# A new order of weight loads and gate products in the head of a Perceiver block, and dense numbers in TensorE's first fillers

## The chip, the cores and the metric

The kernel runs on the 8 NeuronCores of one Trainium2 chip. The batch of 32 is split, four sequences to a core; every core loads all weights and none talks to another. The metric is the device time of the slowest core in microseconds, lower is better.

## The reference

x is [32, 32, 1024], float32 throughout. Three blocks follow one another, each added to x:

```
a  = LN(x);  q = a Wq^T;  k, v = split(ctx[:, :32] Wkv^T);  16 heads, causal
x1 = x  + softmax(q k^T / 8) v Wout^T
x2 = x1 + SSM(LN(x1))           # complex diagonal recurrence, 128 states, 32 tokens, + D * input
z  = LN(x2)
thought = (z[last token] * in_gamma + in_beta) agg_w + agg_b      # one row per sequence
4 times: thought += gelu(LN(thought) d1_w + d1_b) d2_w + d2_b     # d1: 1024x4096, d2: 4096x1024
gate = sigmoid(x2 gate_w + gate_b)                                # 1024x1024, all tokens
out  = x2 + LN(x2 + gate * (thought bc_w + bc_b))
```

The diff touches how the weights come in for the last block, when the gate product is made, and TensorE's first instructions.

## The kernel before, in words

A core holds 4 x 32 = 128 token rows on the partitions. The head computes attention (bank by bank: K, Q, scores, V, output projection), the recurrence (five doubling steps on VectorE), then x2 and z. From there four rows per core go through the agg product (L899) and four feed-forward steps.

A step has 64 pieces of weights of 128x1024 float32 (512 KB): h = 0 to 31 are d1, h = 32 to 63 are d2. A d1 piece is four matmuls side by side in TensorE's column groups (L958), a d2 piece likewise four (L940, `d2_product`). SBUF has 54 slots of one piece. 50 of the pieces are resident (loaded once, in step 0); 14 are streamed in each step through a ring of 4 slots: h = 0, 5, 10, 14, 19, 23, 28, 32, 37, 42, 46, 51, 55, 60. The n-th use of the ring is "turn n"; turns 0 to 13 belong to step 0.

Nearly all loads are issued by SyncE, one after another in an order written by hand. A wait of SyncE therefore holds every load behind it. `load_resident(r)` (L317) waits until the slot is free of what the head kept in it; `load_through_ring(turn)` (L324) waits for x2 (turn 0) or until TensorE has used the piece four turns earlier (`used`). The slots from R_FREE = 15 on hold the head's weights first: Wk, Wv, Wout, B, C, then eight slots R_ACT (x, v, scores, probabilities, oT and so on, later the gate weights), a row slot, z, Wq (later agg), and zT.

```
for r in range(R_ACT):                # 31 residents
    load_resident(r)
for turn in range(RING): load_through_ring(turn)
for k in range(KD): sp.dma_start(gate_slot[k], gate_w[:, k]).then_inc(gate_in[k], 16)
for r in range(R_ACT, AHEAD):         # wait for gate product r - R_ACT
    load_resident(r)
```

After that come the remaining residents in the order of use, between ring turns. TensorE does the whole gate product (L923: eight pieces of gate weights, two matmuls of 128x512 each) after the agg product and ahead of the first d1 piece. While VectorE and others work, TensorE multiplies fillers (`keep_warm`, L782); the first three use a tile of zeros, `warm`. In the d2 half of step 0 a filler follows each piece from h = 48 on.

Of the kernel before, what the change touches and what calls it, by code (L numbers as in the profile page):

```python
# [6 lines left out]
I32 = mybir.dt.int32  # L7
ALU = mybir.AluOpType
# [4 lines left out]
P = 128  # L13
# [33 lines left out]
def build(nc, x, ctxT_d, wkT_d, wvT_d, wqT_d, woT_d, bT_d, cT_d, nu_log, theta_log, Dskip,  # L47
# [18 lines left out]
    with ExitStack() as ctx:  # L66
# [80 lines left out]
        R_WO = R_WV + KL  # L147
        R_B = R_WO + KD
        R_C = R_B + 2
        R_ACT = R_C + 2  # L150
        R_ROWS = R_ACT + 8
        R_Z = R_ROWS + 1
        R_WQ = R_Z + 1
        R_ZT = R_WQ + KD
        assert R_ZT == RES - 1
        wkT = shaped(slots(R_WK, KL), k=KL, n=D)
        wvT = shaped(slots(R_WV, KL), k=KL, n=D)
# [26 lines left out]
        hT = shaped(slots(R_ROWS)[:, D - 2 * P:D], c=2, b=NB, t=SQ)  # L184
        z = slots(R_Z)
        warm = oT.rearrange("p k t -> p (k t)")[:, 0:BANK]
        skip_row = z[:, 0:BANK]
        xc, xcT, kT, qT = (slots(RES + i) for i in range(4))
        x1n, x1nT, xd, x1 = xc, shaped(xcT, k=KD, t=P), kT, qT
# [31 lines left out]
        row_par_in, turned_in, gate_row_in = sem("row_par_in"), sem("turned_in"), sem("gate_row_in")  # L221
        bc_row_in, bc_row_zero = sem("bc_row_in"), sem("bc_row_zero")
        agg_in = [sem(f"agg_in{q}") for q in range(4)]
        AHEAD = R_Z - 2
        IN_FLIGHT = 16
        LATER_BEHIND = {4: 1, 5: 1, 8: 1, 12: 1}
        res_in = [sem(f"res_in{r}") for r in range(IN_FLIGHT)]
# [1 line left out]
        bc_in = [sem(f"bc_in{q}") for q in range(KD)]  # L229
        beta_in, gamma_in, out_done = sem("beta_in"), sem("gamma_in"), sem("out_done")  # L230
        gamma_spread, beta_added = sem("gamma_spread"), sem("beta_added")
        warm_ready = sem("warm_ready")
        ones_ready, skip_full, skip_ready = sem("ones_ready"), sem("skip_full"), sem("skip_ready")

        consts, par_zero, probs_zero, state_zero, c_negated = (
# [48 lines left out]
        def _(sp):  # L284
# [39 lines left out]
                sp.dma_start(slots(RES + turn % RING), ffn_w[through_ring[turn][1]]).then_inc(ring_in[turn % RING], 16)  # L324


            for r in range(R_ACT):
                load_resident(r)
            for turn in range(RING):
                load_through_ring(turn)  # L330
            for k in range(KD):
                sp.dma_start(gate_slot[k], gate_w[:, k]).then_inc(gate_in[k], 16)
            for r in range(R_ACT, AHEAD):
                load_resident(r)
            r = AHEAD
            for turn in range(RING, STREAMED):
                while r < RES and resident[r] < through_ring[turn][1]:
                    load_resident(r)
                    r += 1
                load_through_ring(turn)  # L340
# [31 lines left out]
        @block.gpsimd  # L372
        def _(pool):
            chain = Count(pool_chain)

            def then(instruction):
                pool.wait_ge(pool_chain, chain.one(instruction))

            def where_zero(ap, base, pattern, fill=1.0):
                return nc.gpsimd.affine_select(out=ap, in_=ap, compare_op=ALU.not_equal, fill=fill, base=base,  # L380
                                               pattern=pattern, channel_multiplier=1)


            then(nc.gpsimd.memset(ident, 0.0))
            where_zero(ident, 0, [[-1, P]]).then_inc(consts, 1)
            then(nc.gpsimd.memset(power, -0.5))
            then(nc.gpsimd.memset(half, 0.5))
            nc.gpsimd.memset(ones, 1.0).then_inc(ones_ready, 1)
            nc.gpsimd.memset(row_par, 0.0).then_inc(par_zero, 1)
            quad = shaped(probsT[:, 0, :], j=NB, k=SQ)  # L390
            then(nc.gpsimd.memset(quad, 0.0))
            then(nc.gpsimd.affine_select(out=quad, in_=quad, compare_op=ALU.is_ge, fill=MASKED, base=0,
                                         pattern=[[-SQ, NB], [-1, SQ]], channel_multiplier=1))
            for j in range(NB):
                then(nc.gpsimd.tensor_copy(causal[32 * j:32 * j + 32, :], quad[32 * j:32 * j + 32, j, :]))
            nc.gpsimd.memset(probsT, 0.0).then_inc(probs_zero, 1)
            for s in state:
                nc.gpsimd.memset(s, 0.0).then_inc(state_zero, 1)
            then(nc.gpsimd.memset(row_pick, 0.0))
            where_zero(row_pick[:, 0:NB], 1 - SQ, [[-SQ, NB]]).then_inc(consts, 1)  # L400
            pool.wait_ge(consts, 2)

            def power_of(dst, src, exponent):
                return nc.gpsimd.tensor_tensor(dst, src, exponent, ALU.pow)  # L404


            turns = [0]

            def deviation(dst, variance=veps, exponent=power):
                turns[0] += 1  # L410
                pool.wait_ge(var_in, turns[0])
                power_of(dst, variance, exponent).then_inc(var_out, 1)

            deviation(score_scale)

            pool.wait_ge(gam_in, 1)
            power_of(gam, ssm[:, 12:13], half).then_inc(gam_ready, 1)
            pool.wait_ge(c_in, 16)
            nc.gpsimd.tensor_scalar(cT[:, 1, :], cT[:, 1, :], -1.0, None, ALU.mult).then_inc(c_negated, 1)

            deviation(rstd)
            pool.wait_ge(skip_ready, 2)
            pool.wait_ge(x1n_ready, 2)
            nc.gpsimd.tensor_tensor(xd, x1n, dskip, ALU.mult).then_inc(xd_half, 1)
            pool.wait_ge(xd_half, 1)
            nc.gpsimd.tensor_tensor(xd, xd, x1, ALU.add).then_inc(xd_ready, 1)


            deviation(zscale)
            for n in range(1 + STEPS):  # L430
                deviation(rows_rstd, rows_veps, power.broadcast_to([P, NB]))


            pool.wait_ge(used, used_to(LAST, END_H - 1))
            nc.gpsimd.memset(bc_row, 0.0).then_inc(bc_row_zero, 1)
            then(nc.gpsimd.memset(spread, 0.0))
            for j in range(QUARTERS):
                ins = where_zero(shaped(spread, q=NB, s=SQ), -32 * j, [[-1, NB], [0, SQ]], 0.5)
                then(ins) if j < QUARTERS - 1 else ins.then_inc(spread_ready, 1)

            deviation(rstd)
# [62 lines left out]
        def _(dve):  # L504
# [30 lines left out]
            col = [ssm[:, i:i + 1] for i in range(20)]  # L535


            nc.vector.memset(warm, 0.0).then_inc(warm_ready, 1)
            dve.wait_ge(x_loaded, 16)
            token_stats(halves(x_in))  # L540
            ts(xc, x_in, mv[:, 0:1], None, ALU.subtract).then_inc(xc_ready, 1)
# [227 lines left out]
        def _(pe):  # L769
# [9 lines left out]
            def keep_warm(count, unused=bank(7), moving=warm):  # L779

                for _ in range(count):
                    nc.tensor.matmul(unused, ident, moving[:, 0:unused.shape[1]], start=True, stop=True)  # L782

            pe.wait_ge(warm_ready, 1)
            pe.wait_ge(consts, 1)
            keep_warm(3)

            pe.wait_ge(xc_ready, 1)
            for n in range(2):
                turn(bank(n), blocks_of(xc, *range(4 * n, 4 * n + 4))).then_inc(xcT_full, 1)  # L790

            pe.wait_ge(ctx_in, 16)
            pe.wait_ge(wk_in, 16)
# [123 lines left out]

            row_stats(1)

            for k in range(KD):  # L920
                pe.wait_ge(gate_in[k], 16)
                for n in range(2):
                    last = nc.tensor.matmul(bank(GATE + n), zT[:, k, :], gate_slot[k][:, n * BANK:(n + 1) * BANK],  # L923
                                            start=False, stop=(k == KD - 1))
                last.then_inc(gate_full, 1)
# [10 lines left out]
            def d2_product(h, out, cols, start, stop):  # L936
# [4 lines left out]
                                            piece_of(step, h)[:, n * W4 + cols.start:n * W4 + cols.stop], start=start, stop=stop)  # L941
                return last

            D2 = CHUNKS * PER
            SPLIT_FROM = HALVES - SPLIT - 1
            for step in range(STEPS):
                through = WITH if step == 0 else NB
                for h in range(SPLIT_FROM):
# [12 lines left out]
                    else:  # L961
                        if at == 0:
                            pe.wait_ge(hidT_ready, CHUNKS * step + i + 1)
                        last = d2_product(h, row_bank, slice(0, W4), h == D2, False)
                    last.then_inc(used, 1)
                    if step and h == PER // 2 + 1:
                        row_stats(step + 1)
                    if step == 0 and h >= D2 + PER:
# [110 lines left out]
```

## Time and profile before

| | us |
|---|---|
| median of 2 runs | 287.84 (287.69 to 287.99) |
| the profiled execution | 289.35 |
| its span, slowest core (core 4) | 287.5 |
| spans of the eight cores | 281.4 to 287.5 |
| TensorE matmul busy in the span | 230.7 (80%) |
| queue of loads (q1), share of 16 engines | 87.9% |
| read from memory | 81.50 MB |

All rows below are of core 4 where no other is named. Times in rows count from the start of the span. The span is the slowest core's; the execution's time has about 2 us around it.

### The profile page before, as it was taken

To read this page: it belongs to the slowest core of one execution; us is meant where nothing else is said; L and a number is where in the kernel's file an instruction comes from. 1 tells how busy PE (TensorE), PEld (TensorE's weight loads), DVE (VectorE), ACT (ScalarE), POOL (GpSimd) and SP (SyncE) were. 2 spreads that over 40 slices of the span, in tenths; PEclk is the share of its full clock that TensorE was granted. 3 is DMA by queue.
4 is the path that set the end of the run, shared out by engine and by line. 5 is a ranking of instruction groups with operands and counts; after the bars stand their busy time and mean duration, and the time that the engine had idled before them with its cause. 6 is when DMAs were issued, how large, how long until landed. Compare 5 with 4: busy or idle time off the path is not lost.

```text
span 287.5 us, 5460 instructions; the slowest of 8 cores (281.4 to 287.5 us)
## 1 busy us (share of the span) xinstructions
PE 230.7 (80%) x2440; PEld 108.2 (38%) x2440; DVE 70.7 (25%) x230; ACT 18.3 (6%) x35; POOL 23.1 (8%) x40
## 2 busy tenths in 40 slices
PE   7799848988739600599999874999999998989970
PEld 2699523437304200243234231323452344214620
DVE  3145370052664310000110000331033103301135
ACT  1141110003001000000000000000000000002001
POOL 8100003006001010000000000010001000120000
PEclk9799966999975755589999999699999999999995
DMA  6999999999999999999799999668877886999911
GB/s 187 294 342 328 336 309 340 329 339 336 333 333 333 308 316 320 326 334 303 258 272 295 320 339 342 183 173 283 286 231 246 291 273 198 275 320 336 352 63 73
DMA packets 20982, 82.36 MB, mean 286 GB/s; under 512 B 2744, under 2 KB 2888, under 8 KB 18912
## 3 DMA queue, kind: packets, MB, share of 16 engines
q1 hardware_dynamic: 20668, 82.02, 87.9%
q8 instruction: 19, 0.31, 0.5%
q10 hardware_dynamic: 292, 0.01, 0.1%
q14 instruction: 3, 0.02, 0.0%
HBM read 81.50 MB, written 0.52 MB: 285 GB/s over the span
## 4 chain that ended last, share of the span: by engine, by line
PE 41%; SPq 24%; DMA 23%; issue 10%; POOL 1%; DVE 0%; POOLq 0%; DVEq 0%
SPq L317 21%; PE ps L958 17%; DMA mem<-in_ffn_w_dram 13%; PE ps L940 11%; DMA mem<-in_gate_w_dram 7%; PE ps L923 6%; PE ps L806 5%; DMA mem<-in_WkT_dram 3%; SPq L324 2%; PE ps L796 2%; SPq L305 1%; POOL mem L380 0%; PE ps L893 0%; DVE mem L766 0%; DVEq L66 0%
## 5 line engine op out<-in xcount | busy, mean ns | idle before, releaser
L940 PE MATMUL ps<-mem 128*4 128x256 f32 (+1 forms) x1216 | 60.3, 351 | 7.5 <-DMA mem<-in_ffn_w_dram 7.3
L958 PE MATMUL ps<-mem 128*4 128x512 f32 (+1 forms) x512 | 58.9, 605 | 1.4 <-DMA mem<-in_ffn_w_dram 1.2
L940 PEld LDWEIGHTS ps<-mem 128*4 128x4 f32 x1216 | 31.3, 88 | 37.4 <-DMA mem<-in_ffn_w_dram 13.0
L923 PE MATMUL ps<-mem 128*128 128x512 f32 x32 | 16.8, 692 | 18.4 <-DMA mem<-in_gate_w_dram 18.4
L958 PEld LDWEIGHTS ps<-mem 128*4 128x4 f32 (+1 forms) x512 | 13.4, 89 | 42.4 <-issue 38.5
L404 POOL TENSOR_TENSOR mem<-mem 128x1 f32<-128x1 f32 (+1 forms) x10 | 7.8, 785 | 226.3 <-DVE mem L655 159.8
L782 PE MATMUL ps<-mem 128*128 128x256 f32 (+1 forms) x54 | 24.1, 559 | 2.4 <-POOL mem L380 1.6
L670 DVE STREAM_TRANSPOSE mem<-ps 128x512 f32<-128x512 f32 x8 | 5.7, 717 | 69.1 <-PE ps L958 69.1
L923 PEld LDWEIGHTS ps<-mem 128*128 128x128 f32 x32 | 7.1, 225 | 27.5 <-DMA mem<-in_gate_w_dram 18.6
L722 DVE SCALAR_TENSOR_TENSOR mem<-ps,mem 128x128 f32<-128x128 f32 x4 | 1.3, 336 | 65.1 <-PE ps L940 65.1
L854 PE MATMUL ps<-mem 128*128 128x512 f32 x32 | 16.1, 668 | 0.8 <-DVE mem L605 0.8
L782 PEld LDWEIGHTS ps<-mem 128*128 128x128 f32 x54 | 9.6, 204 | 14.1 <-issue 10.9
L806 PE MATMUL ps<-mem 128*128 128x128 f32 x128 | 14.5, 275 | 0.0
L806 PEld LDWEIGHTS ps<-mem 128*128 128x128 f32 x128 | 14.4, 192 | 0.0
L493 ACT ACTIVATE mem<-mem 128x64 f32<-128x64 f32 x8 | 2.0, 256 | 169.5 <-DVE mem L738 108.5
L899 PE MATMUL ps<-mem 128*4 128x256 f32 x128 | 10.1, 472 | 1.2 <-DMA mem<-in_bc_w_dram 0.9
L854 PEld LDWEIGHTS ps<-mem 128*128 128x128 f32 x32 | 6.8, 216 | 9.5 <-issue 8.5
L446 ACT ACTIVATE mem<-ps 128x512 f32<-128x512 f32 (+1 forms) x11 | 6.9, 633 | 53.2 <-PE ps L773 40.6
L796 PE MATMUL ps<-mem 128*128 128x128 f32 x32 | 5.4, 350 | 2.0 <-DMA mem<-in_WkT_dram 2.0
L899 PEld LDWEIGHTS ps<-mem 128*4 128x4 f32 x128 | 3.5, 101 | 8.4 <-issue 3.3
L796 PEld LDWEIGHTS ps<-mem 128*128 128x128 f32 x32 | 5.3, 263 | 2.2 <-issue 2.2
L653 DVE BATCH_NORM_AGGREGATE mem<-ps 128x2 f32<-128x24 f32 x20 | 3.2, 221 | 11.3 <-PE ps L893 11.3
(146 smaller groups left out, 134.8 us busy)
## 6 DMA issues: line engine op xcount, KB each, us to landing
mem<-in_ffn_w_dram SPq DMA_DIRECT2D x106, 512.0 KB, 8.7
mem<-in_WqT_dram SPq DMA_DIRECT2D x4, 1024.0 KB, 15.1
mem<-in_WoT_dram SPq DMA_DIRECT2D x4, 1024.0 KB, 28.4
mem<-in_agg_w_dram SPq DMA_DIRECT2D x4, 1024.0 KB, 23.2
mem<-in_gate_w_dram SPq DMA_DIRECT2D x8, 512.0 KB, 20.0
mem<-in_bc_w_dram SPq DMA_DIRECT2D x8, 512.0 KB, 8.8
mem<-in_WkT_dram SPq DMA_DIRECT2D x1, 1024.0 KB, 8.8
mem<-in_WvT_dram SPq DMA_DIRECT2D x1, 1024.0 KB, 22.3
```

The costliest lines, as they stand in the source:

```text
L317: sp.dma_start(slots(r), ffn_w[resident[r]]).then_inc(res_in[r % IN_FLIGHT], 16)
L324: sp.dma_start(slots(RES + turn % RING), ffn_w[through_ring[turn][1]]).then_inc(ring_in[turn % RING], 16)
L404: return nc.gpsimd.tensor_tensor(dst, src, exponent, ALU.pow)
L446: return nc.scalar.activation(dst, src, ACT.Copy)
L782: nc.tensor.matmul(unused, ident, moving[:, 0:unused.shape[1]], start=True, stop=True)
L796: last = nc.tensor.matmul(bank(2 + c // 4)[:, c % 4 * P:(c % 4 + 1) * P], wkT[:, k, c * P:(c + 1) * P], ctxT[:, k, :], start=(k == 0), sto ...
L806: last = nc.tensor.matmul(bank(4 + c // 4)[:, c % 4 * P:(c % 4 + 1) * P], wqT[:, c // 2, k, c % 2 * P:(c % 2 + 1) * P], xcT[:, k, :], star ...
L854: last = nc.tensor.matmul(bank(6 + n), oT[:, k, :], woT[:, k, n * BANK:(n + 1) * BANK], start=(k == 0), stop=(k == KD - 1))
L899: last = nc.tensor.matmul(bank_of[32 * j:32 * j + NB, :], turned[:, k, 0:NB], weights[:, j * W4:(j + 1) * W4], start=(k == 0), stop=(k == ...
L923: last = nc.tensor.matmul(bank(GATE + n), zT[:, k, :], gate_slot[k][:, n * BANK:(n + 1) * BANK], start=False, stop=(k == KD - 1))
L940: last = nc.tensor.matmul(out[32 * n:32 * n + NB, :], hidT[i][:, at, :], piece_of(step, h)[:, n * W4 + cols.start:n * W4 + cols.stop], sta ...
L958: last = nc.tensor.matmul(hid_bank(step, i)[32 * j:32 * j + through, :], tT[:, k, 0:through], piece_of(step, h)[:, j % 2 * H4:(j % 2 + 1) ...
```

## The change

The head's slots are laid out anew: the eight slots R_ACT move behind the Wq slots, so they are the last but one to be taken by residents. SyncE now issues 24 residents, then ring turns 0 to 3, then residents 24 to 26, then the eight gate weights with ring turns 4 to 7 between them, then the rest in the order of use. TensorE makes gate product k behind d1 piece h = 14 + 2k of step 0. The tile `warm` is filled by a GpSimd iota and a VectorE multiplication by 0.7390851 rather than with zeros; the first fillers are four products of warm with warm, without waiting for the identity, and three more stand behind the first transposes.

```diff
-        R_ACT = R_C + 2
-        R_ROWS = R_ACT + 8
+        R_ROWS = R_C + 2
         R_Z = R_ROWS + 1
         R_WQ = R_Z + 1
-        R_ZT = R_WQ + KD
+        R_ACT = R_WQ + KD
+        R_ZT = R_ACT + 8
+        counts = oT.rearrange("p k t -> p (k t)")[:, BANK:2 * BANK].bitcast(I32)
-        AHEAD = R_Z - 2
+        RING_BEHIND = R_WO + 5
+        GATE_FROM, GATE_EVERY = 14, 2
...
-            for r in range(R_ACT):
+            for r in range(RING_BEHIND):
                 load_resident(r)
             for turn in range(RING):
                 load_through_ring(turn)
+            for r in range(RING_BEHIND, R_B):
+                load_resident(r)
             for k in range(KD):
                 sp.dma_start(gate_slot[k], gate_w[:, k]).then_inc(gate_in[k], 16)
-            for r in range(R_ACT, AHEAD):
-                load_resident(r)
-            r = AHEAD
-            for turn in range(RING, STREAMED):
+                if k % 2:
+                    load_through_ring(RING + k // 2)
+            r = R_B
+            for turn in range(RING + KD // 2, STREAMED):
                 while r < RES and resident[r] < through_ring[turn][1]:
...
+            nc.gpsimd.iota(counts, pattern=[[1, BANK]], base=1, channel_multiplier=517).then_inc(counted, 1)
             then(nc.gpsimd.memset(ident, 0.0))
...
-            nc.vector.memset(warm, 0.0).then_inc(warm_ready, 1)
+            dve.wait_ge(counted, 1)
+            nc.vector.tensor_scalar(warm, counts, 0.7390851, None, ALU.mult).then_inc(warm_ready, 1)
...
+            def keep_hot(count):
+                for _ in range(count):
+                    nc.tensor.matmul(bank(7), warm[:, 0:P], warm, start=True, stop=True)
             pe.wait_ge(warm_ready, 1)
+            keep_hot(4)
             pe.wait_ge(consts, 1)
-            keep_warm(3)
             pe.wait_ge(xc_ready, 1)
             for n in range(2):
                 turn(bank(n), blocks_of(xc, *range(4 * n, 4 * n + 4))).then_inc(xcT_full, 1)
+            keep_hot(3)
...
-            for k in range(KD):
+            def gate_product(k):
                 pe.wait_ge(gate_in[k], 16)
                 for n in range(2):
                     last = nc.tensor.matmul(bank(GATE + n), zT[:, k, :], gate_slot[k][:, n * BANK:(n + 1) * BANK],
...
+            gate_behind = [GATE_FROM + GATE_EVERY * k for k in range(KD)]
...
                     last.then_inc(used, 1)
+                    if step == 0 and h in gate_behind:
+                        gate_product(gate_behind.index(h))
```

## Rows read from the trace of the kernel before

**Rows 1.** The chain that ended last, shares of the span by line.

```profile
SPq L317 21%; PE ps L958 17%; DMA mem<-in_ffn_w_dram 13%; PE ps L940 11%; DMA mem<-in_gate_w_dram 7%; PE ps L923 6%; PE ps L806 5%; DMA mem<-in_WkT_dram 3%; SPq L324 2%; PE ps L796 2%; SPq L305 1%; POOL mem L380 0%; PE ps L893 0%; DVE mem L766 0%; DVEq L66 0%
```

**Rows 2.** Stretches: start:end, length, busy us (instructions), clock, DMA share, GB/s.

```profile
61.00:81.00 20.00, 16.59 (x66) 9.11 (x66) 10.32 (x25) 2.71 (x5) 5.26 (x3) 1.00 0.99 331
81.00:100.00 19.00, 12.03 (x88) 5.22 (x88) 8.29 (x29) 1.19 (x2) 1.57 (x2) 0.64 1.00 326
100.00:118.00 18.00, 0.00 (x0) 0.00 (x0) 1.79 (x12) 0.00 (x0) 1.01 (x1) 0.50 1.00 319
118.00:135.00 17.00, 16.92 (x36) 7.20 (x40) 0.00 (x0) 0.00 (x0) 0.00 (x0) 0.83 0.99 323
135.00:149.00 14.00, 14.00 (x137) 3.62 (x132) 1.17 (x5) 0.26 (x1) 0.00 (x0) 1.00 0.87 272
149.00:156.00 7.00, 7.00 (x132) 3.38 (x124) 1.05 (x4) 0.26 (x1) 0.00 (x0) 1.00 0.98 276
156.00:165.00 9.00, 7.78 (x66) 2.74 (x62) 0.00 (x0) 0.00 (x0) 0.00 (x0) 1.00 1.01 317
165.00:180.00 15.00, 9.66 (x97) 3.74 (x100) 0.00 (x0) 0.00 (x0) 0.00 (x0) 0.95 0.99 339
180.00:198.00 18.00, 18.00 (x182) 5.31 (x174) 5.33 (x21) 0.26 (x1) 1.01 (x1) 0.85 0.68 215
```

**Rows 3.** The chain that ended last, in order of time: start, us, what.

```profile
80.14 1.47 SPq L317
...
118.08 16.82 PE ps L923 x32
134.90 13.85 PE ps L958 x128
...
159.64 19.96 DMA mem<-in_ffn_w_dram
```

**Rows 4.** SyncE's waits in the whole span: us in total, times, longest.

```profile
SPq L317 <- PE ps L923: 19.9, 7, 11.4
...
SPq L305 <- PE ps L806: 9.1, 1, 9.1
```

**Rows 5.** Loads issued in 90:120, 136:150, whole span: KB, median us to landing.

```profile
mem<-in_ffn_w_dram SPq DMA_DIRECT2D x5, 512.0 KB, 19.3
...
mem<-in_ffn_w_dram SPq DMA_DIRECT2D x10, 512.0 KB, 5.4
...
mem<-in_CT_dram SPq DMA_DIRECT2D x1, 1024.0 KB, 27.7
```

**Rows 6.** TensorE in order of time: core 4 (three rows), then core 1.

```profile
1.62 5.46 PE L782 MATMUL ps<-mem 128*128 128x512 f32 x6 [1.62 <-POOL mem L380]
...
10.60 5.44 PE L796 MATMUL ps<-mem 128*128 128x128 f32 x32 [2.03 <-DMA mem<-in_WkT_dram]
...
61.28 2.84 PE L782 MATMUL ps<-mem 128*128 128x512 f32 x6 [0.78 <-DVE mem L610]
...
10.15 3.81 PE L796 MATMUL ps<-mem 128*128 128x128 f32 x32 [1.40 <-DMA mem<-in_WkT_dram]
```

**Rows 7.** GpSimd and VectorE in order of time, 0 to 12 us.

```profile
1.89 0.53 POOL L389 MEMSET mem<- 128x512 f32 x1
...
4.89 1.29 DVE L528 BATCH_NORM_STATS2 mem<-mem 128x6 f32<-128x512 f32 x2 [3.49 <-DMA mem<-in_x_dram]
```

**Rows 8.** VectorE in order of time, 60 to 136 us.

```profile
80.44 0.70 DVE L637 TENSOR_TENSOR ps<-mem,ps 128x512 f32<-128x512 f32 x1 [0.92 <-PE ps L877]
...
102.20 0.19 DVE L680 TENSOR_TENSOR mem<-mem 128x32 f32<-128x32 f32 x1
```

**Rows 9.** Stretches during the agg products.

```profile
94.00:96.00 2.00, 2.00 (x24) 0.63 (x20) 0.00 (x0) 0.00 (x0) 0.00 (x0) 0.50 1.07 299
96.00:98.00 2.00, 1.51 (x24) 0.46 (x16) 0.35 (x1) 0.00 (x0) 0.00 (x0) 0.88 0.91 301
```

**Rows 10.** The stretch 135:156 on core 0, then on core 1.

```profile
135.00:156.00 21.00, 21.00 (x265) 7.13 (x258) 2.23 (x8) 0.51 (x2) 0.00 (x0) 1.00 0.88 274
...
135.00:156.00 21.00, 21.00 (x255) 8.01 (x248) 2.23 (x8) 0.52 (x2) 0.00 (x0) 1.00 0.93 304
```

More of the change, by code:

```diff
@@ L231, in build @@
         gamma_spread, beta_added = sem("gamma_spread"), sem("beta_added")
-        warm_ready = sem("warm_ready")
+        warm_ready, counted = sem("warm_ready"), sem("counted")
         ones_ready, skip_full, skip_ready = sem("ones_ready"), sem("skip_full"), sem("skip_ready")
```

## The prediction, made before the changed kernel was run

> **What bounds the kernel now.** I read the chain that ended last first [rows 1]: its largest parts are the queue of loads (SyncE waiting to issue, L317) and transfers of feed-forward and gate weights. So I went to the table of stretches [rows 2]. The reader is to see two regimes there. Up to 135 us the 16 DMA engines are 99 to 100% busy at 319 to 331 GB/s and TensorE is often idle (0.00 us busy in 100:118). From 180 us on TensorE is busy all the time and DMA is at 68%. The border is the landing of the last resident weight of step 0: issued at 159.64, landed at 179.60 [rows 3]. From there steps 1 to 3 and the tail follow, which the diff does not touch. So the question is when that last piece lands.
>
> Between gate weight 0 (landed just before 118.08, where its product starts [rows 3]) and that landing lie two weak stretches: 135:149 with 272 GB/s at 87% busy, 149:156 with 276 GB/s [rows 2]. What came before them is in SyncE's waits [rows 4]: it stood 19.9 us over seven waits, 11.4 in the longest, for gate products (residents 31 to 37 go into the gate weights' slots). The queue ran short: a load issued in 136:150 landed after 5.4 us, one issued in 90:120 after 19.3 us [rows 5]. The depth of the queue at issue, in us, is my measure below.
>
> **The order of loads, counted in pieces.** Every piece of the feed-forward and gate weights is 0.524 MB, at 326 GB/s (81:100 [rows 2]) 1.6 us. Step 0 needs 72 of them: 50 residents, 14 streamed, 8 gate. Nothing is added or removed, so what can change is only idle or weak DMA time. Before, gate weight 0 is number 36 (31 residents and 4 ring pieces ahead) and landed at 118.0. A queue without gaps therefore lands number n at 118.0 + 1.6 x (n - 36) in either order. In the new order 24 residents go first, then ring pieces 0 to 3 (25 to 28), residents 24 to 26, gate 0 and 1 (32, 33), turn 4 (34), gates 2, 3, turn 5 (37), gates 4, 5, turn 6 (40), gates 6, 7, turn 7 (43), residents 27, 28, turn 8 (46), four residents, turn 9 (51), three, turn 10 (55), and so on.
>
> **Moved: ring pieces 0 to 3, seven places earlier.** SyncE comes to turn 0 where it issued resident 24, at 80.14 [rows 3]. Turn 0 waits for x2_ready, two additions at L637, the last from 80.44 for 0.70, so 81.1 [rows 8]. SyncE waits 1 us plus whatever the head is late. Queued behind it are all loads, but a queue of 19 us stands [rows 5]: nothing on the path. Ring 0, number 25, lands at 100.4; the rows are ready for the first d1 product when L680 ends at 102.4 [rows 8]. So the first d1 product starts at 102.4 where it started at 134.90 [rows 3].
>
> **Moved: the gate products.** 16.82 us [rows 3] leave the place ahead of d1 and go into d1 (after h = 14, 16, ..., 28). TensorE's work is the same, 16.82 + 13.85 = 30.7 us; it now starts at 102.4, not at 118.08. By itself this gives nothing: d2 can't end before its last piece has landed. It pays only through what it frees, below.
>
> **Added waits of SyncE on `used`.** Turns 4 to 7 stand between gate loads; all later loads are queued behind them. Turn 4 needs the product of h = 0, at 102.4 + 0.9 = 103.3; SyncE is there when number 33 is issued, 81.1 + 8 x 1.6 = 94. Number 33 lands at 113.2, so 10 us of queue are left when it goes on. Turns 5 and 6 follow at d1's pace. A d1 piece is 13.85 / 32 = 0.43 us at clock 1.00, 0.87 at 0.50. A gate product is 16.82 / 8 = 2.10 us at a mean clock of 0.83 [rows 2, 3], so 1.75 us at 1.00 and 3.5 at 0.50. TensorE starts at 0.50, which 100:118 has with an idle TensorE [rows 2]. The agg products, four columns each, began at 91 and had 0.50 in 94:96 and 0.88 in 96:98 [rows 9], so they ran some 5 us until the clock rose; I take the same here and add half of it, 2.6 us. h = 14 is then done at 102.4 + 2.6 + 15 x 0.43 = 111.5, and gate 0 (number 32) is there at 111.6. Turn 8 needs h = 19: 111.5 + 3 x 1.75 + 5 x 0.43 = 119; the last load issued before it (number 45) lands at 132.4, 13 us in hand. Turn 9 needs h = 23, about 124, against 140.4 for number 50. Turn 10 needs h = 28: 102.4 + 2.6 + 29 x 0.43 + 7 x 1.75 = 129.8, against 146.8 for number 54, 17 us in hand. The long stalls of 118 to 136 are gone, and no new one empties the queue. What is late next is the DMA itself.
>
> **The sum.** The stretches from 118 to 180 moved 323 x 17 + 272 x 14 + 276 x 7 + 317 x 9 + 339 x 15 = 19.17 MB in 62 us [rows 2]. At a rate with a full queue they take 19.17 / 0.328 = 58.4 us; 328 is the mean of 331, 319, 323 and 339 GB/s, the full-queue stretches. Gain 3.6 us. With 319 it is 60.1 us (gain 1.9), with 339 56.5 us (gain 5.5). The Trainium skill (HBM Reference, Specifications) gives about 358 GB/s as a core's share when both cores of a pair load; by that page the estimate would be 53.5 us and a gain of 8.5, but no stretch here reaches it.
>
> **The head's fillers.** One iota of 128x512 on GpSimd ahead of the identity: the nearest row is a memset of that shape, 0.53 us [rows 7], the low end; I allow twice that, since it computes what it writes. VectorE then waits for it, but its next work waits for x at 4.89, so that is covered. TensorE: three zero fillers took 5.46 us at the start and 2.84 us at 61 [rows 6], so 1.82 each at the low clock and 0.95 at the full one. Four of them from about 2.4 on end between 6.2 and 9.7; the transposes (1.1 to 1.3 us) started at 7.26. Three more follow, 2.8 to 5.5 us, where TensorE otherwise waited for the k weights until 10.60. The K products took 5.44 us here and 3.81 on core 1 [rows 6]. So they end at the earliest at 7.3 + 1.1 + 2.8 + 3.8 = 15.0, at the latest at 9.7 + 1.3 + 5.5 + 5.4 = 21.9, likely at 9.7 + 1.1 + 2.8 + 3.8 = 17.4, against 16.04: 1.0 earlier to 5.9 later, likely 1.4 later. I cost this at nothing. SyncE stood 9.1 us for the q products [rows 4] while the load issued ahead of that wait took 27.7 us to land [rows 5], so 18 us of queue remained; and turn 4 has the 10 us above. Each us beyond 10 would count in full.
>
> **Rivals.** (a) The weak stretch is not SyncE's. 149:156 had 98% busy engines and still 276 GB/s [rows 2], and core 1 had 304 GB/s in 135:156 where core 0 had 274 [rows 10]: the shared memory may give less to the even cores whatever the queue is. Against it: 100:118 gave 319 to all with a full queue. If half to all of the loss stays, the gain is 0 to 1.8 us: 287. (b) More is gained: rate 339, and step 1 begins at full clock (180:198 has 0.85, 18 x 0.15 = 2.7 us). 287.84 - 5.5 - 2.7 = 279.6, with half of the second 281.0. (c) Slower: TensorE stays at half clock from 102.4 on, because d1 uses few columns. Then h = 28 comes at 102.4 + 29 x 0.87 + 7 x 3.5 = 152.1, and turn 10 goes out 5.3 us after the queue ran dry at 146.8; with 1 us for the weak restart the sum is 3.6 - 6.3 = -2.7, so 290.5. It decides once h = 28 is later than 146.8. Against it: the four-column agg products raised it [rows 9]. (d) The dense fillers leave TensorE with a reduced clock for long. At the mean of 180:198, 0.85, the 80 us of steps 1 to 3 would cost 80 x 0.15 / 0.85 = 14 us: 302 with nothing gained. Against it: real data ran at 1.00 on this core in 61:81 [rows 2]. The Trainium skill (TensorE: Matmul & The Clock Gate, Part 1, the peak-current limiter) says that dense matmuls on three cores of a die lower the clock to 13/16 while zeros don't; the dense products of 61:81 speak against it here.
>
> **How the numbers follow.** The profiled execution took 289.35 us at a span of 287.5; the runs' median is 287.84, 1.5 us less, and I take the difference from the median: 287.84 - 3.6 = 284.2 us (span near 283.9). Core 4 is the slowest and the other even cores have the same dip (core 0 [rows 10]), so the maximum moves with it. Chances: forecast 0.62 (282.3 to 285.9), (a) 0.13, (b) 0.11, (c) 0.11, (d) 0.03. The range leaves out (d), most of (c) and half of (b): 281.0 to 287.9. A measurement of this kernel tells about 2% from no change, 282.1 to 293.6. Faster: (b) and the edge of the forecast, 0.16; slower: (d), 0.03; within: 0.81.
>
> **What would show it.** Right: the first d1 product at 102 to 105, gate products between 111 and 135 with hardly a wait for gate weights; SyncE's waits for gate products gone; 320 GB/s or more in every stretch from 118 to 175; the last resident piece landing near 176 and steps 1 to 3 as long as before. Wrong: DMA below 95% busy after turn 8 to 11 (c), 276 GB/s with a full queue (a), a clock of neither 0.5 nor 1.0 (d), or K products so late that turn 4 goes out after 113.

## The result, and the profile after

The changed kernel takes 294.66 us (median of 11 runs, 292.79 to 295.92), the kernel before beside it 288.44 us (10 runs). The ratio is 1.0219, interval 1.0189 to 1.0249. Forecast were 284.2 us and 281.0 to 287.9: the sign was wrong. The ratio leaves out executions in which one die lags, and of the kernel before three of ten went out so, while the changed kernel has no execution without a lagging pair of cores.

The cores say at once that this is not one slowdown of all. The profiled execution of the changed kernel, by core:

```profile
core 0: 291.9 us, clock 0.852
core 1: 288.3 us, clock 0.845
core 2: 281.3 us, clock 0.916
core 3: 279.1 us, clock 0.925
core 4: 280.9 us, clock 0.923
```

Cores 0 and 1 have a lower mean clock and the longest spans; core 4, 287.5 us before, now takes 280.9. Stretches of core 0 (first block) and of core 4 (second); the last columns are clock, DMA share and GB/s:

```profile
61.00:67.00 6.00, 4.98 (x24) 2.95 (x25) 3.17 (x7) 0.60 (x1) 3.11 (x3) 1.00 1.01 330
68.00:82.00 14.00, 12.23 (x35) 5.54 (x33) 7.36 (x18) 2.11 (x4) 1.16 (x1) 0.84 0.99 327
70.00:71.00 1.00, 1.00 (x4) 0.46 (x3) 0.63 (x2) 0.98 (x3) 0.00 (x0) 0.87 1.08 352
118.00:135.00 17.00, 17.00 (x61) 4.51 (x60) 0.00 (x0) 0.00 (x0) 0.00 (x0) 0.81 1.00 333
180.00:212.00 32.00, 32.00 (x422) 12.20 (x414) 4.71 (x20) 0.51 (x2) 1.01 (x1) 0.81 0.72 215
212.00:227.00 15.00, 15.00 (x123) 3.52 (x118) 4.48 (x18) 0.26 (x1) 1.01 (x1) 0.81 0.66 210
228.00:244.00 16.00, 15.72 (x320) 7.95 (x313) 2.37 (x8) 0.26 (x1) 0.00 (x0) 0.98 0.80 245
229.00:230.00 1.00, 1.00 (x20) 0.36 (x16) 0.11 (x1) 0.00 (x0) 0.00 (x0) 0.89 0.60 90
```

```profile
68.00:82.00 14.00, 9.34 (x25) 3.88 (x23) 8.55 (x21) 2.11 (x4) 0.59 (x2) 1.00 1.00 328
118.00:135.00 17.00, 17.00 (x90) 4.70 (x90) 0.01 (x1) 0.00 (x0) 0.00 (x0) 1.00 0.99 326
180.00:205.00 25.00, 25.00 (x398) 10.63 (x394) 4.12 (x16) 0.51 (x2) 1.01 (x1) 1.00 0.85 256
205.00:240.00 35.00, 34.80 (x516) 13.76 (x508) 10.23 (x41) 0.51 (x2) 1.03 (x2) 1.00 0.83 258
```

The 0.87 of 70:71 and the 0.89 of 229:230 put the two ends at 70.3 and 229.6 us. Between them core 0 never has 1.00: it runs at 0.81, and at 0.50 for 14 us between 86 and 106. 0.81 is neither of the clock's two levels (1.0 is 2.4 GHz, 0.5 is 1.2). I call that **held**. In the head it costs nothing, since the DMA is the bound there: 333 GB/s in 118:135 with the lower clock. In steps 1 and 2 it costs in full, as TensorE's rows show, core 0 first, then core 4 (start, us):

```profile
177.91 5.43 PE L972 MATMUL ps<-mem 128*4 128x512 f32 x40
...
195.27 17.00 PE L953 MATMUL ps<-mem 128*4 128x256 f32 x304
212.14 5.43 PE L972 MATMUL ps<-mem 128*4 128x512 f32 x40
```

```profile
177.43 4.47 PE L972 MATMUL ps<-mem 128*4 128x512 f32 x40
...
191.67 14.03 PE L953 MATMUL ps<-mem 128*4 128x256 f32 x304
205.79 4.48 PE L972 MATMUL ps<-mem 128*4 128x512 f32 x40
```

The d2 half of step 1 takes 17.00 instead of 14.03 us, the whole step 34.2 instead of 28.4. From the start of step 1 to the end of the span core 0 needs 291.9 - 177.9 = 114.0 us, core 4 280.9 - 177.4 = 103.5: the hold costs 10.5 us. Both cores began step 1 within 0.5 us of each other.

**The part I had worked out** is seen on core 4, whose clock was not held. The stretches that answer to [rows 2], in the changed kernel on core 4:

```profile
100.00:118.00 18.00, 16.20 (x88) 4.05 (x88) 1.55 (x8) 0.26 (x1) 0.00 (x0) 0.87 1.00 318
...
135.00:149.00 14.00, 8.46 (x104) 2.01 (x94) 1.11 (x4) 0.26 (x1) 0.00 (x0) 0.75 1.01 333
149.00:156.00 7.00, 6.12 (x37) 1.45 (x37) 0.00 (x0) 0.00 (x0) 0.00 (x0) 0.52 0.99 336
156.00:165.00 9.00, 8.02 (x70) 2.70 (x70) 0.00 (x0) 0.00 (x0) 0.00 (x0) 1.00 1.02 341
```

The dip is gone: 333 and 336 GB/s where there were 272 and 276. A load issued in 136:150 now lands after 18.7 us, where it took 5.4 [rows 5], and SyncE no longer waits for gate products [rows 4]:

```profile
mem<-in_ffn_w_dram SPq DMA_DIRECT2D x9, 512.0 KB, 18.7
```

In order of time, core 4: the first gate product, and the last resident piece, which answers to the last of [rows 3]:

```profile
90.86 19.92 DMA mem<-in_gate_w_dram
110.82 1.99 PE ps L936 x4
...
157.03 18.73 DMA mem<-in_ffn_w_dram
```

It lands at 175.76 (157.03 + 18.73), forecast 176; before 179.60. Core 4 was the slowest core before and gains 6.6 us of span. The kernel's time goes by the slowest core, and the slowest that is not held here, core 5, has 284.1 us (the forecast for the span was 283.9), so without the hold the gain would have been about 3.4 us.

The head of the changed kernel on core 4:

```profile
1.91 5.50 PE L793 MATMUL ps<-mem 128*128 128x512 f32 x8 [1.91 <-DVE mem L544]
7.87 1.06 PE L779 MATMUL ps<-mem 128*128 128x128 f32 x8 [0.46 <-DVE mem L547]
8.77 2.74 PE L793 MATMUL ps<-mem 128*128 128x512 f32 x6
11.35 3.73 PE L808 MATMUL ps<-mem 128*128 128x128 f32 x32
```

The K products end at 15.1, 1.0 us earlier than before, at the early end of my bounds. They take 3.73 to 3.81 us on every core; in the kernel before they took 3.81 to 6.51, on six of eight cores more than 4. So the fillers did what one would want of them, and the cores of a pair came closer together. The output projection began at these times on cores 0 to 7 (the first row of L854 or L866 on each): before 44.20, 42.30, 44.80, 43.60, 44.37, 46.12, 43.60, 42.22; after 43.87, 43.48, 44.11, 43.05, 43.42, 43.82, 43.42, 43.95. The cores of a pair (0 and 1, 2 and 3, ...) stood 1.2 to 1.9 us apart and now 0.4 to 1.1.

### The profile page after: what moved, and what is told of

It reads as the page before. It is cut to its first block, busy times and chain, and to the rows that moved or that the text cites. A ratio compares the mean times of both kernels' runs of the same rounds, so it can differ in the third digit from the quotient of the medians.

```text
span 291.9 us, 5477 instructions; the slowest of 8 cores (279.1 to 291.9 us)
## 1 busy us (share of the span) xinstructions
PE 252.9 (87%) x2448; PEld 108.5 (37%) x2448; DVE 70.7 (24%) x230; ACT 18.3 (6%) x35; POOL 23.6 (8%) x41
## 4 chain that ended last, share of the span: by engine, by line
PE 59%; DMA 16%; issue 10%; DVE 9%; SPq 2%; POOL 2%; DVEq 0%; POOLq 0%; ACT 0%
PE ps L972 20%; DMA mem<-in_ffn_w_dram 16%; PE ps L953 9%; PE ps L936 6%; PE ps L866 6%; PE ps L818 5%; PE ps L793 3%; SPq L319 2%; PE ps L911 2%; PE ps L889 2%; PE ps L779 1%; PE ps L880 1%; PE ps L808 1%; PE ps L837 1%; POOL mem L409 1%
## 5 line engine op out<-in xcount | busy, mean ns | idle before, releaser
L972 PE MATMUL ps<-mem 128*4 128x512 f32 (+1 forms) x512 | 70.6, 684 | 5.2 <-DVE mem L686 2.9
L953 PE MATMUL ps<-mem 128*4 128x256 f32 (+1 forms) x1216 | 66.6, 370 | 7.4 <-DMA mem<-in_ffn_w_dram 7.2
L953 PEld LDWEIGHTS ps<-mem 128*4 128x4 f32 x1216 | 31.5, 90 | 43.2 <-DMA mem<-in_ffn_w_dram 16.8
L788 PE MATMUL ps<-mem 128*128 128x256 f32 (+1 forms) x48 | 21.3, 556 | 0.8 <-DVE mem L616 0.8
L936 PE MATMUL ps<-mem 128*128 128x512 f32 x32 | 19.1, 728 | 0.0
L866 PE MATMUL ps<-mem 128*128 128x512 f32 x32 | 16.2, 670 | 0.8 <-DVE mem L611 0.8
L818 PE MATMUL ps<-mem 128*128 128x128 f32 x128 | 14.5, 275 | 0.0
L818 PEld LDWEIGHTS ps<-mem 128*128 128x128 f32 x128 | 14.4, 192 | 0.0
L788 PEld LDWEIGHTS ps<-mem 128*128 128x128 f32 x48 | 8.6, 212 | 12.1 <-issue 10.5
L936 PEld LDWEIGHTS ps<-mem 128*128 128x128 f32 x32 | 6.3, 219 | 13.2 <-issue 12.2
L793 PE MATMUL ps<-mem 128*128 128x512 f32 x14 | 9.1, 811 | 1.9 <-DVE mem L544 1.9
L911 PE MATMUL ps<-mem 128*4 128x256 f32 x128 | 9.5, 457 | 1.3 <-DVE mem L686 1.0
L866 PEld LDWEIGHTS ps<-mem 128*128 128x128 f32 x32 | 6.8, 217 | 9.6 <-issue 8.6
L793 PEld LDWEIGHTS ps<-mem 128*128 128x128 f32 x14 | 3.5, 267 | 6.0 <-issue 4.0
```

Source lines behind the costliest of these rows:

```text
L793: nc.tensor.matmul(bank(7), warm[:, 0:P], warm, start=True, stop=True)
L818: last = nc.tensor.matmul(bank(4 + c // 4)[:, c % 4 * P:(c % 4 + 1) * P], wqT[:, c // 2, k, c % 2 * P:(c % 2 + 1) * P], xcT[:, k, :], star ...
L866: last = nc.tensor.matmul(bank(6 + n), oT[:, k, :], woT[:, k, n * BANK:(n + 1) * BANK], start=(k == 0), stop=(k == KD - 1))
L911: last = nc.tensor.matmul(bank_of[32 * j:32 * j + NB, :], turned[:, k, 0:NB], weights[:, j * W4:(j + 1) * W4], start=(k == 0), stop=(k == ...
L953: last = nc.tensor.matmul(out[32 * n:32 * n + NB, :], hidT[i][:, at, :], piece_of(step, h)[:, n * W4 + cols.start:n * W4 + cols.stop], sta ...
L972: last = nc.tensor.matmul(hid_bank(step, i)[32 * j:32 * j + through, :], tT[:, k, 0:through], piece_of(step, h)[:, j % 2 * H4:(j % 2 + 1) ...
```

## The experiments

Each group ran on one chip with the kernel before beside it. An execution is counted as held when it takes more than 290.5 us. All of these have at least one pair of cores with a mean clock below 0.87; the others spread from 283 to 290.4. The limit misses some: seven executions below it also have such a pair, all of them with the new order (order_b 1, zero_seven_b 1, zero_mid 3, behind_wait 1, order_stagger 1), since a held pair can end as early as 285.5 us there. Where that changes a count, the count by the clock stands beside it. The chips were of two kinds, and this decides most of the reading.

**Group 1, a chip that does not hold.** order_only undoes the fillers, fillers_only makes them alone, zero_seven makes them zeros, dense_three keeps three dense ones.

```diff
# order_only: changed kernel with
-            keep_hot(4)            # at the start
-            keep_hot(3)            # behind the transposes
+            keep_warm(3)           # zeros, at the start, as before
# zero_seven: changed kernel with
+            nc.vector.memset(warm, 0.0).then_inc(warm_ready, 1)   # in place of iota and multiplication
# dense_three: changed kernel with keep_hot(3) at the start and none behind
# fillers_only: kernel before with iota, multiplication, keep_hot(4) and keep_hot(3)
```

> The changed kernel with the head's fillers as before: three products with a tile of zeros, none behind the transposes. Loads and gate products keep the new order. Fillers theory (the dense fillers bring the pair of cores into a clock near 0.81 for some 160 us, the new order alone is good): ratio 0.975 to 0.99 to before, about 283 us, every core's mean clock at 0.89 or more, and the last d2 piece of step 0 about 4 us earlier than before. Order theory (the gate products among the d1 pieces make TensorE dense enough to lose clock): ratio 1.02, 294 us, at least one pair of cores with a mean clock near 0.85. Chance theory (the reduced clock is the chip's state and no kernel's): as often in the kernel before as here.

> The kernel before with the changed fillers alone: four dense products at the start, three behind the transposes. Fillers theory: at least one pair of cores at a mean clock near 0.84, from about 68 us on; TensorE-bound steps 1 and 2 take 34 us each instead of 28, so 297 to 303 us, ratio 1.03 to 1.05. Order theory: ratio 1.00, clock 0.89 to 0.92 on all cores.

> The changed kernel with a tile of zeros in place of the dense numbers, seven fillers as in the changed kernel. If the density of the numbers matters (current): no pair at 0.85, about 283 us, ratio 0.98; the k products run at the low clock on most cores as before (5.4 us). If it is the number of fillers, or that TensorE is busy without a gap from 2 us on: 294 us, ratio 1.02, a pair at 0.85.

> The changed kernel with dense fillers, but only three at the start and none behind the transposes. If each dense product adds to a sum that trips the reduced clock: fewer pairs at 0.85 than in the changed kernel (there 1 to 4 of 4 pairs in each run), 283 to 290 us. If what matters is that the k products of all cores then run at the full clock together: 294 us as in the changed kernel. If dense fillers play no part: as order_only.

Measured, median and ratio: order_only 284.13, 0.9863 (0.9837 to 0.9889); zero_seven 284.14, 0.9885 (0.9845 to 0.9926); dense_three 284.49, 0.9883 (0.9862 to 0.9904); fillers_only 288.35, 1.0002 (0.9975 to 1.0029). So the new order alone gives what was forecast for it (284.2 / 287.84 = 0.987), and the fillers cost and bring nothing here. The changed kernel itself was not run on this chip; zero_seven, with zeros, is the nearest. fillers_only went against the fillers theory. But this chip treats the clock otherwise. order_only, core 0:

```profile
12.00:15.00 3.00, 3.00 (x29) 2.97 (x28) 1.53 (x7) 0.18 (x2) 0.00 (x0) 1.00 1.02 325
16.00:30.00 14.00, 13.57 (x105) 13.36 (x103) 5.27 (x33) 3.84 (x7) 0.55 (x1) 0.83 1.01 338
...
53.00:68.00 15.00, 13.34 (x34) 5.98 (x34) 4.72 (x9) 0.60 (x1) 2.81 (x2) 0.84 1.01 335
...
180.00:240.00 60.00, 59.80 (x902) 24.34 (x898) 14.37 (x56) 1.02 (x4) 3.02 (x3) 1.00 0.82 258
```

It goes to 0.81 for some 15 us at a time and comes back, in the head, where it is hidden, and steps 1 and 2 run at 1.00. One of order_only's four runs took 298.23 us with die 1 at 0.82 to 0.84.

**Group 2, a chip that holds.** The changed kernel again, with four dense products and none behind the transposes, with three and three, and the fillers alone again.

```diff
# dense_four: changed kernel with
-            keep_hot(3)            # behind the transposes
# dense_six: changed kernel with
-            keep_hot(4)
+            keep_hot(3)
# after_again: the changed kernel; fillers_again: as fillers_only
```

> The changed kernel once more, beside its neighbours, since order_only (ratio 0.986), zero_seven (0.989) and dense_three (0.988) were all faster and fillers_only gave 1.000. Combination theory (seven dense products and the new order together bring the clock near 0.81): ratio 1.02, 294 us, at least one pair of cores with a mean clock near 0.85. Chance theory (the first measurement fell on a chip that lowers the clock more readily): ratio 0.985, 284 us, all cores at 0.89 or more.

> The changed kernel without the three dense products behind the transposes; the four at the start stay. Combination theory: if the ones behind the transposes are what puts the k and q products of every core at the full clock at once, ratio 0.985 as dense_three; if four at the start are enough, ratio 1.02. Chance theory: 0.985.

> The changed kernel with three dense products at the start and three behind the transposes. Combination theory with the three behind as the trigger: ratio 1.02, a pair of cores near 0.85. With the sum of dense products as the trigger: between 0.99 and 1.02. Chance theory: 0.985.

> The kernel before with the seven dense fillers, a second time and beside the changed kernel. Combination theory: ratio 1.00 again with the changed kernel at 1.02 in the same hour. If the changed kernel is at 0.985 here, the fillers cost nothing in either order on this chip, and fillers_again gives 1.00 as well.

Held executions: after_again 5 of 5 (median 296.03), dense_four 4 of 5 (293.08), dense_six 3 of 4 (294.76), fillers_again 4 of 5 (299.77), the kernel before 4 of 7 (292.95). fillers_again is held without the new order, against the combination theory, but so is the kernel before; 4 of 5 and 4 of 7 can't be told apart. Whether the fillers matter at all can't be told from so few.

**Group 3, a chip that holds, more executions each.** The order alone, zeros in the seven fillers, and zeros in the nine later fillers.

```diff
# order_b: as order_only; zero_seven_b: as zero_seven; after_b: the changed kernel
# zero_mid: order_b with
+            nc.gpsimd.memset(blank, 0.0).then_inc(blank_ready, 1)     # blank: 512 free columns of z
-            keep_warm(3)           # at x1
+            keep_warm(3, moving=blank)
-            keep_warm(6)           # behind the B products
+            keep_warm(6, moving=blank)
```

> The changed kernel, the yardstick of this group. The chips so far lower the clock in two ways: one (the chip of order_only, dense_three, zero_seven, fillers_only) goes to 0.81 for 9 to 15 us at a time on all cores, the other (the chip of after_again, dense_four, dense_six, fillers_again) holds a pair of cores at 0.81 from 68 to 227 us. On the second kind: a pair near 0.85 in nearly every execution, 294 to 296 us. On the first kind: 284 to 285 us.

> The new order of loads and gate products with the head's fillers as before, again. Fillers theory, on a chip of the second kind: the hold comes in about four of ten executions as in the kernel before, its undisturbed executions take 282 to 284 us and the held ones 292. Order theory: held in nearly every execution, 294 us. On a chip of the first kind both say 284 us.

> Seven fillers of zeros in the changed kernel, again. On a chip of the second kind: if the dense numbers matter, held as seldom as order_b, 283 us where not held; if it matters that all cores reach the k products warm and in step, held in nearly every execution, 294 us. On a chip of the first kind 284 us.

> order_b with zeros also in the nine fillers at x1 and behind the B products (60 to 76 us), which now multiply the attention output. The hold begins at 68 us, between these two groups. If current at that moment decides: never held, 283 us in every execution, and it is the best version. If the clock's hold follows from the projection and B products alone: held as often as order_b. Either way the recurrence part keeps its length (zeros keep the clock up as they did at the start).

| kernel | held | a held pair, by the clock | median us | executions up to 290.5 us |
|---|---|---|---|---|
| before | 10 of 33 | 10 of 33 | 288.97 | 286.6 to 290.2 |
| after_b | 10 of 13 | 10 of 13 | 294.93 | 285.9 to 286.7 |
| zero_seven_b | 9 of 13 | 10 of 13 | 295.15 | 285.5 to 289.5 |
| order_b | 2 of 10 | 3 of 10 | 286.25 | 285.5 to 287.2 |
| zero_mid | 3 of 12 | 6 of 12 | 286.72 | 285.5 to 288.0 |

With the new order the seven fillers raise the share of held executions. By time it is 10 of 13 against 2 of 10 (by chance 1 in 80, exact test), by the clock 10 of 13 against 3 of 10 (1 in 25), and with each one's variant of zeros added 20 of 26 against 9 of 22 (1 in 57). The density of the seven doesn't matter to it: zeros are held as often as dense numbers. Zeros in the later fillers don't prevent it either. The profiled execution of zero_seven_b, by core, and core 5's page (tenths of full clock in 40 slices):

```profile
core 2: 292.0 us, clock 0.857
core 3: 291.5 us, clock 0.858
core 4: 289.9 us, clock 0.852
core 5: 292.6 us, clock 0.856
```

```profile
PEclk9999977999866768888875888888888999999995
```

order_b is also the version with the lowest median: 0.9929 (0.9900 to 0.9958) against the kernel before, with fewer held executions than the changed kernel. That is a gain of 2.0 us, less than the 3.6 forecast. The three executions of after_b that are not held give 0.9925 (0.9879 to 0.9971): where the changed kernel isn't held it gains as much, and what sets it apart is how often it is held.

The price of a hold isn't the same in both kernels. On all chips that hold, the kernel before took 299.9 us in the mean of its 29 held executions and 288.3 in the other 55; the changed kernel 295.2 in 33 and 286.7 in 4. So the changed kernel is the faster one in either case. Its median is the slower one because 33 of 37 are held against 29 of 84, and over all executions the means are 294.3 and 292.3, 0.7% apart where the first medians are 2.2% apart. Why a hold costs the kernel before more stays open.

**Group 4, a chip that holds: is it the step of the cores?** stagger lets the odd cores do three more fillers; behind_wait puts the three behind the k weights' landing; after_blank tries the later fillers once more.

```diff
# stagger: changed kernel with
+            core = nc.partition_id(engines=[mybir.EngineType.PE])
             ...
             keep_hot(3)
+            with nc.If(core % 2 == 1):
+                keep_hot(3)
# behind_wait: changed kernel with
-            keep_hot(3)            # behind the transposes
             pe.wait_ge(wk_in, 16)
+            keep_hot(3)
# after_blank: changed kernel with zero_mid's edit; after_c: the changed kernel
```

> The changed kernel again, the yardstick of this group. So far, counting executions with a pair of cores held at 0.81 from 68 us and over 290 us long: changed kernel 11 of 11, 5 of 5 and 10 of 13; zero_seven_b 9 of 13; order_b 2 of 10; zero_mid 3 of 12; the kernel before 10 of 33 on that chip. On a chip that holds the clock: again 8 of 10 or more, 295 us. On the other kind: 284 us.

> The changed kernel with three more fillers (2.7 us) behind the transposes on the odd cores alone, so that the two cores of each pair begin the projection 2 to 4 us apart instead of 0.1 to 1.1; every core's k products still run at the full clock. In-step theory (the hold comes when the two cores of a pair are dense at the same moments): held in 3 of 10 or fewer, undisturbed executions 283 to 286 us, which would make it the best version. Warm-head theory (the hold comes because the cores are warm and busy without a gap from 2 us on, whatever the distance): held in 8 of 10, 295 us.

> The changed kernel with the three dense products moved behind the wait for the k weights, which land at different times on the two cores of a pair (9.4 to 11.1 us). In-step theory: the projections of a pair begin 1 to 1.5 us apart, held in about half of the executions. Warm-head theory: held in 8 of 10.

> The changed kernel with zeros in the nine fillers between 60 and 76 us. Current at the moment decides: not held, 284 us. In-step and warm-head theories: held in about 8 of 10 as the changed kernel, since the projection and the products with B stay.

Held: after_c 7 of 8 (median 294.06), after_blank 7 of 7 (295.18), behind_wait 10 of 14 (294.64), stagger 4 of 12 (287.92), the kernel before 7 of 23 (289.03). In stagger's profiled execution the projections began at 46.12 on core 2 and 47.45 on core 3, and after 69 us the clock stays up (this execution is one of those that were not held):

```profile
46.12 15.79 PE L870 MATMUL ps<-mem 128*128 128x512 f32 x32 [0.83 <-DVE mem L611]
```

```profile
69.00:80.00 11.00, 9.49 (x40) 5.35 (x39) 5.50 (x15) 2.11 (x4) 2.00 (x1) 1.00 1.00 329
180.00:220.00 40.00, 39.90 (x544) 14.69 (x540) 9.18 (x36) 0.77 (x3) 2.01 (x2) 1.00 0.83 256
```

The numbers in the later fillers are out as the cause (after_blank). behind_wait lies between its two expectations, about half and 8 of 10, and decides nothing.

**Group 5, a chip that holds: the control, which controls only in part.** stagger's cores also reach the projection 2 to 3 us later and branch. late_in_step was to have both on all cores; order_stagger puts the distance on the order alone.

```diff
# late_in_step: stagger with
-            with nc.If(core % 2 == 1):
+            with nc.If(core % 2 < 2):
# order_stagger: order_only with, behind the wait for the k weights,
+            with nc.If(core % 2 == 1):
+                keep_warm(3)
```

> The control of stagger: the same branch on the core's number, but its condition holds on every core, so all eight do the three further fillers and stay in step, as late as stagger's odd cores. In-step theory: held again in 8 of 10 executions (changed kernel so far 33 of 37 on chips that hold, stagger 4 of 12), 294 to 298 us. If stagger was better only because it begins later or has a branch: held in about 3 of 10, 288 us. On a chip that doesn't hold: 287 us and nothing learned.

> The new order with the old three zero fillers (order_only), and three more fillers ahead of the k products on the odd cores. The k products run at the full clock on the odd cores, and the distance within a pair is the fillers' 2.7 us more or less what the loads make of it. In-step theory: held in 1 to 3 of 10, no more often than order_b (2 of 10), undisturbed executions 283 to 287 us, ratio 0.985 to 0.995. Warm-head theory: half the cores warm, 5 of 10.

late_in_step: held 7 of 7 (median 296.07; ratio 1.0294, 1.0246 to 1.0341). Its core 2 begins the projection at 46.17, core 3 at 45.99, and core 2 is held:

```profile
46.17 16.25 PE L870 MATMUL ps<-mem 128*128 128x512 f32 x31 [0.83 <-DVE mem L611]
```

```profile
69.00:80.00 11.00, 10.45 (x45) 6.19 (x44) 5.50 (x15) 2.11 (x4) 2.87 (x2) 0.88 1.00 333
180.00:220.00 40.00, 40.00 (x480) 14.39 (x476) 8.61 (x35) 0.51 (x2) 1.01 (x1) 0.81 0.71 221
```

Against stagger's 4 of 12 that is 1 in 80 by chance, on two chips of the same kind. But the two differ in more than the distance. TensorE's first fillers on core 2, late_in_step first, stagger second:

```profile
1.91 6.33 PE L793 MATMUL ps<-mem 128*128 128x512 f32 x8 [1.91 <-DVE mem L544]
```

```profile
5.42 5.35 PE L793 MATMUL ps<-mem 128*128 128x512 f32 x8 [5.42 <-issue]
```

In late_in_step they begin at 1.91 us on all eight cores, as in the changed kernel; in stagger at 4.0 to 6.3. So late_in_step has the late projection (45.7 to 46.6 us, stagger's even cores 46.1 to 47.1), but not the late start of TensorE. It shows that a later projection alone doesn't prevent the hold. Whether the distance, the late start or the branch did it in stagger, it leaves open.

order_stagger: held 4 of 6 (294.32; 5 of 6 by the clock), against the expectation of at most 3 in 10. It has both, the late start (4.1 to 7.2 us) and the distance (the pairs of its profiled execution, not a held one, stood 1.5 to 3.3 us apart), and its k products ran at full clock on every core (3.73 to 3.84 us). Six executions don't contradict stagger's twelve, but they don't repeat it either.

## Why the prediction was wrong, by its own steps

- **The order of loads, the moved ring pieces, the gate products, the waits on `used`: right.** First d1 product at 100.5 (102.4 forecast), first gate product at 110.8 (111.6), last piece at 175.76 (176), no stretch under 318 GB/s up to 165. The gain up to the start of step 1 was 182.16 - 177.43 = 4.7 us where the sum had 3.6; the full rate over 118:165 was 332 GB/s in place of 328, and 165:180 can't be compared, since step 1 begins in it. Another 1.9 us came after it, 1.5 of them because step 1 began at full clock on core 4 (4.47 us for its first 40 products, 6.00 before), which I had in rival (b) at 2.7. Measured without the fillers: 0.9863 (284.1 us) on the chip of group 1, and 0.9929 (286.25 us) on that of group 3, where the order was worth less than forecast.
- **The cost of the head's fillers: the step that failed.** I worked out when the K products would end, found slack for it, and took zero ("I cost this at nothing"). The time was indeed covered. What I left out was what the fillers do to the clock some 60 us later: with them 10 of 13 executions had a held pair, with the old three 3 of 10, and the medians were 294.93 and 286.25 us on one chip, 8.7 us for a term put at nothing. The fillers made the K products of every core run at full clock and brought the cores of a pair closer together; which of the two it was, if either, isn't shown.
- **Rival (d) was what happened, with a chance of 0.03.** Its sign and place were right: a clock of neither 0.5 nor 1.0 in steps 1 and 2. Its price was too high (14 us, all three steps; measured 10.5, as the hold ends at 230), and its cause, dense numbers against zeros, was wrong: zero_seven_b. The row that I set against it (1.00 in 61:81 [rows 2]) came from one execution of a kernel that, as later runs showed, is held in 29 of 84 executions on chips that hold. Two runs and one profile can't show a thing that comes three times in ten.
- **The range** took the median of before as safe and let only the change's own steps move it. A change of how often an execution is held moves the median by 6 to 9 us at a stroke.

The Trainium skill (TensorE: Matmul & The Clock Gate, Part 1, the peak-current limiter) says that dense matmuls on three cores of a die bring the whole die to 13/16 and that all-zero operands don't. The level agrees (0.81). The rest does not here: of the 98 executions of the changed kernel and its variants with a held pair on the chips that hold, 79 had one or two held pairs and 66 had no die with both of its pairs held, and fillers of zeros raised the share of held executions as much as dense ones, though the projection after them multiplies real data in every kernel. For this kernel the measurements decide.

**What stays open.** Shown: with the new order the seven fillers raise the share of held executions; neither their numbers nor those of the later fillers matter much. Not shown: by what. The distance of the cores in a pair is the best candidate. In the profiled executions on chips that hold, the pairs held stood 0.05 to 1.02 us apart at the projection, and none of the 25 pairs more than 1.1 us apart was held. But most of those 25 are from executions that weren't held at all, late_in_step differs from stagger in the start of TensorE too, and order_stagger speaks against it. It may also need a head of cold and warm cores mixed as in order_b. What the hold waits for is open as well: in 12 of the 14 held pairs profiled it began 25 to 27 us after the start of the projection (at 69 to 71 us; in late_in_step, whose projection is later, at 73), in one of dense_six at 82 us, and in one of behind_wait at 15 us.

## What to carry to other kernels

Read the clock of every core, not the slowest core's mean, and ask of both kernels in how many executions a pair of cores is held: a change that only shifts that share moves the median more than the 0.7 to 1.4% it gains in the schedule. Compare held executions with held ones, the others with the others, and the shares by themselves; a median over both kinds mixes the three. Work is not free just because its time is covered: ask what it does to the clock later on. And look in the trace whether a control really differs in one thing only. In a DMA-bound stretch, look at how deep the queue of loads is where the issuing engine waits; moving 16.8 us of products off the place that freed the slots, and the first ring pieces seven places ahead, gave 4.7 us on core 4 up to the start of step 1.

## What the runs showed of the hardware that I had not expected

- A hold lasts a fixed time: 70.3 to 229.6 us on core 0 and 70.5 to 229.8 on core 1 of the changed kernel, and 70.7 to 229.5 on core 2 in after_again. In all 14 held pairs profiled it lasted 159 to 161 us, also where it began at 15.3 (behind_wait) or 81.7 (dense_six). It comes to the two cores of a pair within 0.2 us.
- Chips differ: on one of the groups' five the 0.81 came on all eight cores of every profiled execution, for up to 15.1 us at a time, first at 14 to 24 us and again at 55 to 59; none of fillers_only's ten executions there was held, and the kernel before was in none of 13 over 290.5 us. On the other four, and in the first measurement, the kernel before was over it in 4 of 7, 10 of 33, 7 of 23, 5 of 11 and 3 of 10.
- Fillers of zeros raise the clock as dense ones do: zero_seven's K products took 3.73 us on all eight cores, as with the dense fillers.
